# Ranks of a pair of batches taken in the even attention step, their slot writes done by the end of the next odd step, and another order of the last steps

## The edit

In an even step (p == 0) the ranks are now computed behind group 3 instead of group 7, picked in group 4 instead of at the step's end, and converted in the same group instead of in group 1 of the next odd step. The four pairs of indirect writes move from groups 4 and 7 of the odd step and 4 and 7 of the following even step to groups 5 and 7 of the even step and 1 and 4 of the odd step. In the last step the count, rank and pick of the last pair but one are done inside the step. Behind the last step, slots and tokens have a second buffer, and counts, writes and the scale of the last batch stand in another order. The loop begins at step 5 instead of 7.

```diff
@@ -1009,8 +1009,8 @@
         peak, total, better, places, both_slots = (
             sb("r_" + n, s) for n, s in (("peak", [P, 2 * TT]), ("total", [P, 2 * TT]), ("better", [P, 2 * TT, EXPERTS]),
                                          ("places", [P, 2, 2 * TT]), ("both_slots", [P, 2 * TT])))
-        slot = sb("r_slot", [P, 2, 2 * TT], I32)
-        token = sb("r_token", [P, 2 * TT, LINE], I32)
+        slots = sb("r_slot", [P, 2, 2, 2 * TT], I32)
+        tokens = sb("r_token", [P, 2, 2 * TT, LINE], I32)
         ps_s = psum("c_ps_s", [P, 2, 512])
         ps_t = psum("c_ps_t", [P, 2, 512])
         ps_o = psum("c_ps_o", [P, 4, S])
@@ -1049,11 +1049,11 @@
 
         def steps(eng, step):
 
-            for n in range(7):
+            for n in range(5):
                 step(n, n // 2, n % 2)
-            with eng.Fori(0, (B - LEAD - 7) // 2) as i:
-                step(i * 2 + 7, i + 3, 1)
-                step(i * 2 + 8, i + 4, 0)
+            with eng.Fori(0, (B - LEAD - 5) // 2) as i:
+                step(i * 2 + 5, i + 2, 1)
+                step(i * 2 + 6, i + 3, 0)
             for n in range(B - LEAD, B):
                 step(n, n // 2, n % 2)
 
@@ -1207,7 +1207,9 @@
                 pool.wait_ge(count_step, j * (2 * TT + 1) + t1 + 1)
                 pool.sem_inc(counted, 1)
 
-            def pool_slots(pool, j, ready, landed, t0, t1):
+            def pool_slots(pool, j, ready, landed, t0, t1, late=0):
+
+                slot, token = slots[:, late], tokens[:, late]
 
                 pool.wait_ge(picked_ready, ready)
                 after(pool, scattered, landed)
@@ -1218,7 +1220,8 @@
                 pool.sem_inc(taken, 1)
                 nc.gpsimd.tensor_copy(slot[:, :, t0:t1], places[:, :, t0:t1]).then_inc(slots_ready, 1)
 
-            def pool_scatter(pool, t, ready):
+            def pool_scatter(pool, t, ready, late=0):
+                slot, token = slots[:, late], tokens[:, late]
                 pool.wait_ge(slots_ready, ready)
                 pool.sem_inc(taken, 1)
                 for c in range(2):
@@ -1259,30 +1262,32 @@
                             pool_scale(pool, n - 1, 1 - p)
                         if g == 1 and p == 0 and earlier(n, 4):
                             pool_count(pool, i - 2, i - 1, i - 2, 0, 2 * TT)
-                        if p == 1 and earlier(n, 5):
-                            if g == 1:
+                        if p == 0 and earlier(n, 4):
+                            if g == 4:
                                 pool_slots(pool, i - 2, i - 1, (i - 2) * (4 * TT * 16), 0, 2 * TT)
-                            if g in (4, 7):
-                                pool_scatter(pool, g // 5, i - 1)
-                            if not has(n + 1) and g in (3, 6):
-                                pool_scatter(pool, TT + g // 5, i - 1)
-                        if p == 0 and earlier(n, 6) and g in (4, 7):
-                            pool_scatter(pool, TT + g // 5, i - 2)
+                            if g in (5, 7):
+                                pool_scatter(pool, g // 6, i - 1)
+                        if p == 1 and earlier(n, 5) and g in (1, 4):
+                            pool_scatter(pool, TT + g // 4, i - 1)
+                        if g == 6 and not has(n + 1):
+                            pool_count(pool, last - 1, last, last - 1, 0, 2 * TT)
                 pool.wait_ge(k.blanked, 16 * 6)
+                last = B // 2 - 1
                 steps(pool, step)
-                last = B // 2 - 1
-                pool_count(pool, last - 1, last, last - 1, 0, 2 * TT)
                 pool_slots(pool, last - 1, last, (last - 1) * (4 * TT * 16), 0, 2 * TT)
                 pool_scatter(pool, 0, last)
                 pool_scatter(pool, 1, last)
+                pool_count(pool, last, last + 1, last, 0, TT)
+                pool_scatter(pool, 2, last)
                 pool_scale(pool, B - 1, 1)
-                pool_scatter(pool, 2, last)
                 pool_scatter(pool, 3, last)
-                for t in range(0, 2 * TT, TT):
-                    pool_count(pool, last, last + 1 + t // TT, last + t // TT, t, t + TT)
-                    pool_slots(pool, last, last + 1 + t // TT, last * (4 * TT * 16), t, t + TT)
-                    for u in range(t, t + TT):
-                        pool_scatter(pool, u, last + 1 + t // TT)
+                pool_slots(pool, last, last + 1, 0, 0, TT, 1)
+                pool_scatter(pool, 0, last + 1, 1)
+                pool_scatter(pool, 1, last + 1, 1)
+                pool_count(pool, last, last + 2, last + 1, TT, 2 * TT)
+                pool_slots(pool, last, last + 2, 0, TT, 2 * TT, 1)
+                pool_scatter(pool, 2, last + 2, 1)
+                pool_scatter(pool, 3, last + 2, 1)
                 pool.wait_ge(scattered, 16 * 2 * NT)
                 pool.sem_inc(taken, 1)
 
@@ -1547,6 +1552,8 @@
                             dve_moments(dve, n - 1)
                         if g == 0 and earlier(n, 2):
                             dve_logits(dve, n - 2, p, ps_m[:, 0])
+                        if g == 4 and p == 0 and earlier(n, 4):
+                            dve_pick(dve, i - 1, ps_m[:, 1], 0, 2 * TT)
                         if p == 1 and earlier(n, 3):
                             if g == 4:
                                 dve_compare(dve, 0, 2 * TT)
@@ -1558,13 +1565,12 @@
                             dve_max_out(dve, n + 1, 0)
                         if g == 5 and has(n + LEAD):
                             dve_rest(dve, n + LEAD)
-                    if p == 0 and earlier(n, 4):
-                        dve_pick(dve, i - 1, ps_m[:, 1], 0, 2 * TT)
                     if front:
                         dve_max_parts(dve, n + 1, 1)
+                    else:
+                        dve_pick(dve, i, ps_s[:, 1], 0, 2 * TT)
                 steps(dve, step)
                 last = B // 2 - 1
-                dve_pick(dve, last, ps_s[:, 1], 0, 2 * TT)
                 dve_logits(dve, B - 2, 0, ps_s[:, 0])
                 dve_compare(dve, 0, TT)
                 dve_choose(dve, 0, TT)
@@ -1692,8 +1698,6 @@
                                 pe_logits(pe, n - 2, ps_m[:, 0])
                             pe.wait_ge(tm_out, 2 * n + 1)
                             after(pe, o_read, n - 1)
-                            if p == 1 and earlier(n, 5):
-                                pe.wait_ge(picked_ready, i - 1)
                             pe_max(pe, n, 1)
                         if g == 1 and (not isinstance(n, int) or n > 0):
                             pe.wait_ge(tm_out, 2 * n + 2)
@@ -1706,6 +1710,8 @@
                         if g == 5 and front:
                             after(pe, o_read, n)
                             pe.wait_ge(tm_out, 2 * n + 2)
+                            if p == 0 and earlier(n, 4):
+                                pe.wait_ge(picked_ready, i - 1)
                             pe_max(pe, n + 1, 0)
                         if g == 6 and earlier(n, 1):
                             after(pe, o_read, n)
@@ -1713,14 +1719,15 @@
                             if not front:
                                 pe.wait_ge(max_done, HEADS * B)
                             pe_x3(pe, n - 1, 1 - p, q_view if front else late_turn)
-                        if g == 7 and p == 0 and earlier(n, 4):
-                            pe.wait_ge(tm_out, 2 * n + 3)
+                        if g == 3 and p == 0 and earlier(n, 4):
+                            pe.wait_ge(o_read, n)
                             pe_rank(pe, i - 1, ps_m[:, 1], 0, 2 * TT)
+                        if g == 7 and not front:
+                            pe_rank(pe, i, ps_s[:, 1], 0, 2 * TT)
                     pe_values(pe, n, p, G - 2)
                     pe_values(pe, n, p, G - 1)
                 steps(pe, step)
                 last = B // 2 - 1
-                pe_rank(pe, last, ps_s[:, 1], 0, 2 * TT)
                 pe_logits(pe, B - 2, ps_s[:, 0])
                 pe.wait_ge(o_read, B - 1)
                 pe_out(pe, B - 1)
```

## The computation

```python
x = x + _L0_xattn_ref(_layernorm(x), ctx_1024, ctx_1024, ...)
x = x + _L0_ffn_ref(_layernorm(x), ...)
x = x + _L1_xattn_ref(_layernorm(x), ctx_1024, ctx_1024)   # 16 heads, window of 128
x = x + _L1_ffn_ref(_layernorm(x), ...)                    # 8 experts, 2 for each token

def _L1_ffn_ref(hidden_states, router_weight, w1, w2):
    ...
    logits = x @ router_weight
    probs = jax.nn.softmax(logits, axis=-1)
    _, topk_idx = jax.lax.top_k(probs, K)
    routing_map = jax.nn.one_hot(topk_idx, E, dtype=probs.dtype).sum(axis=1)
    local_probs = probs * routing_map
    y = jnp.einsum('th,ehf->tef', x, w1)
    y1, y2 = jnp.split(y, 2, axis=-1)
    g = jax.nn.silu(y1) * y2
    o = jnp.einsum('tef,efh->teh', g, w2)
    out = jnp.einsum('teh,te->th', o, local_probs)
```

## Where the time went without the edit

| | |
|---|---|
| time, median of 3 runs | 1393.69 us (1390.83 to 1395.09) |
| time of the profiled execution | 1395.8 us |
| its span | 1394.2 us |
| TensorE busy (PE) | 1117.1 us, 80% |
| VectorE busy (DVE) | 792.1 us, 57% |
| GpSimd busy (POOL) | 769.1 us, 55% |
| ScalarE busy (ACT) | 438.5 us, 31% |
| 64 indirect writes of the table, GpSimd L1225 | 65.0 us, mean 1016 ns |
| job table finished, last operation of the attention's stage | at 1029.91 us |

### Its profile

One profiled execution on the slowest core, in us unless ns is written; L12 is line 12 of the kernel. 1 busy time (PEld: TensorE's weight loads), 2 busy tenths in 40 slices (PEclk: granted clock), 3 DMA queues, 4 the chain that ended last, 5 costly groups with the idle time before them and its releaser, 6 DMA issues. The chain is left out here.

```text
span 1394.2 us, 24186 instructions
## 1 busy us (share of the span) xinstructions
PE 1117.1 (80%) x6053; PEld 762.3 (55%) x6054; DVE 792.1 (57%) x1891; ACT 438.5 (31%) x820; POOL 769.1 (55%) x995
## 2 busy tenths in 40 slices
PE   2688732699999999817999999999429999999994
PEld 2576511466666666514556655665216766666663
DVE  1465474588888888626777888776222222222221
ACT  0343300222222212113655665654203222222221
POOL 1255631266566666523656887887734555555553
PEclk7799965899999999966999999999759999999997
DMA  8456422211111100024566655762203443333332
GB/s 150 157 204 216 176 72 49 55 34 46 42 26 45 45 23 0 1 64 96 149 161 152 154 161 149 172 153 77 64 14 54 63 61 58 55 57 56 57 58 30
DMA packets 140983, 120.50 MB, mean 86 GB/s; under 512 B 61329, under 2 KB 124818, under 8 KB 140930
## 3 DMA queue, kind: packets, MB, share of 16 engines
q1 hardware_dynamic: 78690, 75.31, 20.9%
q0 software_dynamic: 22848, 33.48, 11.6%
q10 hardware_dynamic: 39392, 11.08, 3.8%
HBM read 78.68 MB, written 40.73 MB: 86 GB/s over the span
## 5 line engine op out<-in xcount | busy, mean ns | idle before, releaser
L1394 DVE TENSOR_REDUCE c_negmax<-c_ps_s 128x2 f32<-128x512 f32 x256 | 164.4, 682 | 44.7 <-PE c_ps_s L1594 44.1
L1804 POOL DMA_INDIRECT out_dram<-e_y,e_row x71 | 112.0, 1578 | 133.5 <-DMA out_dram<-e_y,e_row 111.2
L1920 PE MATMUL e_ps_h<-w,e_xT 128*128 x568 | 184.2, 468 | 1.5 <-ACT e_xT L1826 1.5
L925 PE MATMUL f_ps_h<-guT,b_qT 128*128 128x352 f32 x512 | 164.2, 476 | 3.8 <-ACT b_qT L772 3.7
L1357 ACT ACTIVATE c_probs<-c_ps_t 128x1024 f32<-128x1024 f32 x128 | 131.1, 1024 | 106.3 <-PE c_ps_t L1606 105.1
L1619 PE MATMUL c_ps_o<-c_probs,c_va 128*32 128x256 f32 x1024 | 122.1, 385 | 11.7 <-POOL c_probs L1174 11.7
L1920 PEld LDWEIGHTS e_ps_h<-w,e_xT 128*128 128x128 f32 x568 | 103.2, 192 | 49.7 <-issue 4.0
L925 PEld LDWEIGHTS f_ps_h<-guT,b_qT 128*128 128x128 f32 x512 | 97.9, 196 | 58.6 <-issue 10.4
L936 PE MATMUL f_ps_d<-dnT,f_hqT 128*128 128x256 f32 (+1 forms) x384 | 97.3, 396 | 17.6 <-DVE x L843 15.7
L1937 PE MATMUL e_ps_y<-w,e_gT 128*128 (+1 forms) x426 | 105.6, 384 | 3.6 <-DVE e_y L1861 3.6
L1592 PE MATMUL c_ps_s<-c_kst,c_qst 96*128 96x256 bf16 x512 | 98.8, 285 | 7.7 <-DVE c_negmax L1394 4.1
(11 more groups left out here) (284 smaller groups left out, 2199.1 us busy)
## 6 DMA issues: line engine op xcount, KB each, us to landing
k_parts<-a_kp POOLq DMA_DIRECT2D x16, 384.0 KB, 3.1
c_kst<-k_parts SPq DMA_DIRECT2D x32, 192.0 KB
q_parts<-c_qp SPq DMA_DIRECT2D x16, 384.0 KB, 9.7
c_qst<-q_parts SPq DMA_DIRECT2D x32, 192.0 KB
w<-in_L_ffn_w_dram ACTq DMA_DIRECT2D x8, 704.0 KB, 5.3
a_x<-in_x_dram SPq DMA_DIRECT2D x16, 256.0 KB, 3.8
a_ctx<-in_ctx_dram SPq DMA_DIRECT2D x16, 256.0 KB, 4.7
a_ck<-in_ctx_heads_dram SPq DMA_DIRECT2D x16, 256.0 KB, 3.2
```

The lines of the kernel that those rows point to most:

```text
L925: a = nc.tensor.matmul(ps_h[:, q, 0:HALF], qT[:, p, t, c], k.guT[:, c, q * HALF:(q + 1) * HALF], start=(c == 0), stop=(c == CH - 1))
L1394: nc.vector.tensor_reduce(negmax[:, h], ps_s[:, j].rearrange("p (t s) -> p t s", t=TT), X, ALU.max, negate=True).then_inc(max_done, 1)
L1804: pool.indirect_dma_start(out, bass.IndirectOffsetOnAxis(ap=row[:, p:p + 1], axis=0), yt[:, p], None, compute_op=ALU.add).then_inc(added, 16)
L1920: m = nc.tensor.matmul(ps_h[:, p, q, 0:EF], xT[:, p, c], w1[:, bass.ds(off + (c * 2 * EF + q * EF), EF)], start=(c == 0), stop=(c == CH - 1))
```

## Measured

Run time went up by 0.8%.

The change made the kernel slower: 1402.21 us (median of 5 runs, 1400.73 to 1407.27) against 1391.36 us (5 runs, 1390.61 to 1395.09). The ratio is 1.008, with a 95% interval of 1.0054 to 1.0107.

What follows compares the result with a forecast made beforehand. TensorE was taken to set the pace in the window attention, waiting for GpSimd at each step's end. The end's -9 us and the even and odd steps' +5 us summed to -4 us, 1389.7 us; range 1382 to 1397.

Steps and rivals of the forecast that it cites:

- The path: End of an attention step: TensorE waits for GpSimd's last cut, needed by the last two value products before the next scores.
- The step that failed: Even steps inside the stage: some 0.8 us per step should reach TensorE, +4 us over five steps.
- The delay: Even step on GpSimd: with the conversion added and two writes moved, the last cut ends about 1.8 us later.
- The odd steps: Odd attention steps: a pair of writes replaces the conversion and its 1.09 us wait, about +0.2 us each, +1 us in all.
- The end: Last attention step and the GpSimd chain to the job table: fewer writes and ranking hidden behind writes, together -9 us.
- its split of 2.8 and 6 us: Last step's cut about 2.8 us earlier with two write blocks fewer; reordered counts and second buffer behind it about 6 us.
- The way to end slower: Attention steps: GpSimd full in even steps, +15.6 us against -9, about 1400 us; slower outcome given chance 0.17.

## Looking back

### Why the prediction was wrong

It foresaw 1389.7 us: a gain of 9 us at the end, a loss of 4 us in even steps and of 1 us in odd ones, taken from 1393.69 us. Measured were 1402.21 us, against 1391.36 us before: 10.9 us slower instead of 4 us faster.

The main cause is one block of two indirect writes in each even step, moved from behind the fifth of the eight groups to behind the sixth. GpSimd works in program order, so the seventh and eighth cuts of the probabilities (the two selects of a group) wait for it, and TensorE needs them for the step's last value products, which stand ahead of the next step's first scores. In a looped even step TensorE waited 2.13 us for cuts, where the kernel before shows no such wait. With this block alone moved in the kernel before, the looped even steps 8, 10 and 12 grew by 2.1 to 2.4 us and the time was 1.0083 of before (interval 1.0057 to 1.0109). With it taken out of that place in the changed kernel, 18.1 of the 20.9 us that steps 4 to 14 had lost came back, and the time was 0.997 of before (0.9947 to 0.9993).

Point by point:

- **The path** was named rightly: the last two cuts at the end of an even step, and TensorE behind them. But it said that TensorE waits for GpSimd at each step's end already; before, the looped even steps 8, 10 and 12 show no wait for a cut, and the looped odd ones 0.7 to 0.8 us.
- **The step that failed** is the term "some 0.8 us per even step should reach TensorE; over the five even steps ... +4 us". The six even steps 4 to 14 lost 16.9 us, 2.0 to 3.4 us each. Three things were wrong in the term. The delay was put at 1.8 us; from the first cut of a step to the end of its last cut passed 17.67 us before in step 12 and 17.91 us in step 10, and 20.28 us after in step 10, which is 2.4 to 2.6 us more. The part that TensorE would absorb was put at 1.0 us; from the end of the last cut to the next step's first scores passed 1.43 us before (923.94 to 925.37, of which 0.32 us were a wait for the copied maxima) and 1.04 us after (889.64 to 890.68), so only 0.4 us were absorbed. And six steps carry it, not five, since step 4 now writes a block between its cuts too. Not all of the 16.9 us is this delay: behind steps 4 and 12 and in step 14 TensorE's clock fell (below), and steps 4 and 12 are 0.8 to 0.9 us longer than 6, 8 and 10.
- **What the delay consists of.** The prediction named the conversion of the slots and the moved block, and did not say how they make 1.8 us. The conversion in the even step delayed nothing there: the copy of the maxima waited 0.58 us for VectorE behind it, and began 13.3 us behind the step's first cut, against 13.4 us before. With the block taken out and the conversion kept in the step, 17.90 us passed from the first cut to the end of the last one. The delay arises behind that copy, with the block (2.7 us from the end of the copy to the seventh cut). At its old place the block covered waits of GpSimd: with only the block moved away, GpSimd stood idle for 1.75 us for exponentials and 0.60 us for the maxima.
- **The odd steps** were put at +1 us; the five steps 5 to 13 lost 4.0 us. With the block taken out of the even step, the looped odd steps still took 22.3 to 22.5 us, against 21.5 to 22.1 us before. So this loss is tied to something that stayed in place there: the writes behind group 1 of the odd step, the early ranks or the early conversion. TensorE's waits for cuts in these looped odd steps rose only from 0.7 to 0.8 us to 1.05 to 1.07 us. With the early ranks alone, two of the three were no longer than before (21.25 and 21.97 against 21.62 and 22.13 us) and one was (22.94 against 21.48), so the ranks alone show no regular loss. No run moved the writes of the odd step alone, so its cause stays open.
- **The end** was put at -9 us, and the traces show -8.9 us (2.6 in the last step, 6.3 behind it). By place its split of 2.8 and 6 us fits too. By cause it does not hold: the 6 us behind the last step were credited to the new order there, but with the old order of the last steps put back the stretch behind was 3.5 us longer and the last step 1.5 us shorter, 2.1 us in all. The rest was gained with the writes in their new places and the old order.
- **The way to end slower** that it named, about 1400 us with the whole delay reaching TensorE in six even steps and 0.8 us in odd ones, came nearest to what happened (the odd steps lost 0.8 us each on average), and the slower outcome was given a chance of only 0.17. Its reason, a full GpSimd, is not borne out: in the even step read, GpSimd idled for 1.8 us in three waits just ahead of the block. The order was at fault, not the load.

Step 14 is less regular. There TensorE waited 2.88 us for the copied maxima, against 1.04 us before, and its clock fell behind it (below). In the changed kernel with the block taken out, the same step took 24.4 us, and in the kernel before with only the block moved behind the sixth group 25.5 us, against 24.6 us before, so a part of its +3.4 us need not be the block's.

### What to carry to other kernels

On an engine that works in order, the question for a piece of side work is not how busy the engine is but what it waits for at that place: the same 2.4 us of writes were free where GpSimd waited for exponentials and cost 2 us a step one group later. Work that the next stage needs at once, here the last two cuts of a step, must have no side work between it and its inputs; side work belongs ahead of a wait that would be there anyway, or behind the step's last hand-over. When a delay is followed to the waiting engine, what it can absorb is read in the trace at that place, by row (here a wait of 0.32 us, and 0.4 us were absorbed), and is not a guess.

### What the runs showed of the hardware

A small VectorE operation grew tenfold where it met GpSimd's late cut and subtraction. The timeline of the kernel after, GpSimd and VectorE, even step 10:

```profile
887.22 1.76 DVE L1409 TENSOR_TENSOR c_mres<-c_negmax,c_ms 128x16 f32<-128x16 f32 x1
887.38 0.42 POOL L1174 TENSOR_SCALAR_AFFINE_SELECT c_probs<-c_probs 128x256 f32<-128x256 f32 x1
887.76 1.16 POOL L1181 TENSOR_TENSOR c_qp<-c_qres,c_qp 128x512 bf16<-128x512 f32 x1
```

The subtraction of 128x16 has a median of 176 ns in both kernels. It took 1.76 us in five even steps of the kernel after and 0.26 us at most in the kernel before, as in the kernel before with only the block moved; in the step shown it ended at 888.98, within 0.1 us of GpSimd's subtraction. The Trainium skill, GPSIMD Engine Reference, section Key points, says that GpSimd shares its SBUF interfaces with VectorE and contends with VectorE instructions that have two SBUF inputs. This operation has two, and the trace agrees. It cost little here, since TensorE turns these maxima only in the next step (at 892.67).

TensorE's clock fell three times in steps 4 to 14 of the kernel after, each time behind a stretch with waits, and once in those of the kernel before. The windows of the kernel after, at the start of step 14; the columns are length, busy time of each engine with its instructions, granted clock, DMA share and GB/s:

```profile
958.00:962.50 4.50, 1.62 (x17) 0.63 (x14) 0.71 (x4) 1.02 (x1) 0.49 (x2) 1.00 0.52 141
962.50:969.80 7.30, 7.30 (x38) 6.16 (x39) 3.02 (x6) 2.05 (x2) 1.28 (x3) 0.53 0.08 29
```

TensorE was busy for 1.62 of 4.50 us, waiting for the copied maxima, and in the 7.30 us that follow the granted clock averaged 0.53, close to the lower level of 1.2 GHz; a pair of score matmuls took 0.63 us there and 0.38 us at the full clock. The other two falls stand behind the waits for the last two cuts of steps 4 and 12: TensorE was busy for 1.15 of 3.00 us (748 to 751) and for 2.36 of 4.00 us (931 to 935), and then the granted clock averaged 0.62 (751 to 755.5) and 0.58 (935 to 939). Behind the same waits of steps 6, 8 and 10 it did not fall. In the kernel before it fell in step 14 only (0.62 from 948.5 to 953). So in some places a wait at the end or start of a step cost more than its own length.
